# Four sign slots instead of two, two of them in another tensor, and ScalarE's program one chunk further ahead, in a two-layer graph network on one Trainium2 core

## The chip, the cores and the metric

The program runs on one core of a Trainium2 chip. The metric is the device time of one execution in microseconds (us). The kernel before took 1333.63 us, the median of three runs from 1329.81 to 1336.34.

## What is computed

There are 8192 nodes with 64 features each and a dense 8192 x 8192 adjacency of int32 zeros and ones. Layer 0 adds neighbours; layer 1 is a graph attention whose scores are a sum of a row term and a column term behind a leaky ReLU.

```python
h = relu(layernorm(x))
x = x + (adj == 1) @ h + h                    # layer 0
h = relu(layernorm(x))
wh = h @ weight_w
e = (wh @ a_src)[:, None] + (wh @ a_dst)[None, :]
e = leaky_relu(e, 0.01)
attention = softmax(where(adj > 0, e, -1e9), axis=1)
x = x + attention @ wh + bias                 # layer 1
```

## The kernel before, in words

The rows are cut into 64 tiles of 128, four tiles to a superblock, 16 superblocks. Layer 0 streams the adjacency once through SBUF, adds the neighbours on TensorE, and keeps the edges as packed bits in `words`. Layer 1 reads these bits alone. Since the exponential of a leaky ReLU of s + d is a product of a row factor and a column factor on each side of zero, layer 1 needs no exponential for each edge: it needs, for each edge, the sign of s + d, and two masked products with prepared columns (`gparts`, in three bf16 parts for each side).

Layer 1 goes by superblock s and chunk c, written (s,c): 16 source tiles against the superblock's 512 destination rows. A superblock has four chunks, 0 to 3; for the first 11 superblocks chunk 0 is computed already during layer 0 (the "pairs", with tensors `pair_edges` and `pair_sign`, their sums stored to `partial_sums`), and only chunks 1 to 3 are left. A chunk has two halves, h = 2c and 2c + 1. One chunk passes through the engines so:

- ScalarE, `signs`: eight activations for a half write the signs of s + d (L348) into a slot of `sign`. There are two slots, h % 2. Before a half it waits on `low_ready` until the split of two halves earlier has read its slot.
- VectorE, `edges_of` and `split`: eight instructions spread the packed bits into bytes (L356); for each half one instruction ANDs edges and signs (L380) and one XORs that out of the edges (L383). These are the two masks. A spread waits until TensorE has done the chunk two before.
- TensorE, `multiply1`: 128 matmuls for a chunk (64 for a half, L399; the last chunk L416) add both masks times `gparts` into PSUM. Superblocks alternate between two sets of four banks.
- At a superblock's end ScalarE's `copy_first` copies the first part of the sums out of PSUM (L1250), VectorE's `finish` adds the other two (L1306), the stored sums of chunk 0 for the first 11 superblocks (L1313), scales by row factors and divides (L1318 to L1336). The stored sums are loaded by SyncE and added up over their three parts by GpSimd in two instructions (L1458, L1461); GpSimd also adds the bias (L1467). `finish(s)` stands in VectorE's program behind chunk 3 of superblock s + 1 while that one has three chunks, behind its chunk 2 later, and the next superblock's first product waits for it.

Each engine runs its program in the order written; semaphores tie them. The program has two blocks. The first holds layer 0 and, at its end, the start of layer 1: the products of chunks (0,1), (0,2), (0,3) and (1,1), and the masks of (1,2). The second holds the rest; a flag that is read at its start chooses between this path and a general one. Between the blocks stands a barrier: every engine's part of the second block begins with a wait for a release that comes when all five have reached it. ScalarE's second block is a loop over superblocks whose body mixes the rest of the signs of s + 1, `copy_first(s)` and the first signs of s + 2. SyncE loads each superblock's row of s into one of two buffers `s_rows` when the signs of the superblock two before are done (L338).

Of the kernel before, what the change touches and what calls it, by code (L numbers as in the profile page):

```python
# [10 lines left out]
U16 = mybir.dt.uint16  # L11
# [7 lines left out]
def gnn_two_layers(  # L19
# [56 lines left out]
    def done(k):  # L76
        return k + HEAD

    ctx = ExitStack()
    with ctx:  # L80
        def sb(name, shape, dt):
            return ctx.enter_context(nc.sbuf_tensor(name, shape, dt))

        def sem(name):
            return ctx.enter_context(nc.semaphore(name))
# [24 lines left out]
        def region(lo, size, dt):  # L110
            return arena[:, lo:lo + size].bitcast(dt)
# [38 lines left out]
        sign = region(32 * KB, 8 * KB, I8).rearrange("p (s t i) -> p s t i", s=2, t=CT // 2)  # L150
        sums = region(52 * KB, SUP * 2 * DE * 4, F32).rearrange("p (b g d) -> p b g d", b=SUP, g=2)
        s_rows = region(40 * KB, 4 * KB, F32).rearrange("p (s i) -> p s i", s=2)
# [8 lines left out]
        pair_sign = sb("pair_sign", [P, 2, CT, 2 * P], I8)  # L161
# [24 lines left out]
        def wait_apart(eng, s, value):  # L186


            eng.wait_ge(s, value)
            eng.sem_inc(waited[eng.engine], 1)  # L190
# [112 lines left out]
        signs_ready, low_ready, masks_ready = sem("signs_ready"), sem("low_ready"), sem("masks_ready")  # L303
# [20 lines left out]
        HC = CT // 2  # L324
        NH = 2 * NCH
# [5 lines left out]
        def order(s, par, c, lo):  # L331

            if lo:
                return s * (NCH - 1) + c - 1, (par * (NCH - 1) + c - 1) % 2
            return s * NCH + c - NE, (c + NE) % 2

        def load_s(sp, s, par):
            sp.dma_start(s_rows[:, par, :], s_sups[s].broadcast_to([P, SUPW])).then_inc(s_in[par], 16)  # L338

        def signs(act, s, par, h, lo):  # L340

            v, _ = order(s, par, h // 2, lo)
            if h == 2 * lo:
                wait_apart(act, s_in[par], (s - par) * 8 + 16)
            wait_apart(act, low_ready, done(v * 2 + h % 2 + 1 - 2))
            for k in range(HC):
                t = h * HC + k
                last = nc.scalar.activation(sign[:, h % 2, k, :], s_rows[:, par, :],  # L348
                                            ACT.Sign, bias=d_col[:, t:t + 1])
            last.then_inc(signs_ready, 1)  # L350

# [17 lines left out]
        def split(dve, s, par, h, lo):  # L369

            v, slot = order(s, par, h // 2, lo)
            u, n2 = v * 2 + h % 2, HC * SUPW // 2
            part = slice((h % 2) * n2, (h % 2 + 1) * n2)
            e16 = edges[:, slot, :, :].rearrange("p t i -> p (t i)").bitcast(U16)[:, part]
            l16 = low[:, slot, :, :].rearrange("p t i -> p (t i)").bitcast(U16)[:, part]
            g16 = sign[:, h % 2, :, :].rearrange("p t i -> p (t i)").bitcast(U16)
            dve.wait_ge(edges_ready, v + 1)
            dve.wait_ge(signs_ready, done(u + 1))

            nc.vector.tensor_tensor(l16, e16, g16, ALU.bitwise_and).then_inc(low_ready, 1)  # L380
            dve.wait_ge(low_ready, done(u + 1))

            nc.vector.tensor_tensor(e16, e16, l16, ALU.bitwise_xor).then_inc(masks_ready, 1)  # L383
# [39 lines left out]
        with nc.Block() as block:  # L423
            @block.sync
            def _(sp):
                for k in range(2):
                    sp.dma_start(x_all[:, k].rearrange("p (s b) d -> p s (b d)", b=SUP),
                                 x_rows[:, k * (NS // 2):(k + 1) * (NS // 2), :]).then_inc(x_in[k], 16)

                def body(turn, pair=None):  # L430
                    for m in range(4 * NB):

                        if first(turn):
                            if m >= 4:
                                wait_early(sp, m // 2 - 2, m % 2)
                        else:
                            sp.wait_ge(clamped, done(turn * (4 * NB) + m + 1 - 4))
                        sp.dma_start(adj_in[:, m % 4, :],
                                     adj_rows[turn, m // 4, :, (m % 4) * QUART:(m % 4 + 1) * QUART]
                                     ).then_inc(adj_landed[m % 4], 16)  # L440
                turns(sp, body)

                for s in range(2):
                    sp.wait_ge(kept, done(T - 1 + s))
                    load_s(sp, s, s)
                sp.wait_ge(x1_stored, 16 * NS)
                sp.wait_ge(wh_stored, 16 * NS + 16)
                sp.wait_ge(s_stored, 16 * NS + 16)
# [402 lines left out]
            def _(act):  # L851
# [97 lines left out]
                def copy_s(sup):  # L949
                    act.wait_ge(s_turned, sup + 1)  # L950
                    act.wait_ge(s_stored, sup * 16 + 16)
                    nc.scalar.activation(s_row[:, :], psum[0:SUP, 6, 0:P], ACT.Copy).then_inc(s_copied, 1)
                    act.wait_ge(s_copied, done(sup + 1))
                    act.dma_start(s_blocks[sup], s_row[:, :]).then_inc(s_stored, 16)
# [47 lines left out]
                def body(turn, pair=None):  # L1002
                    sup = turn - 1
                    for r in range(2 * NB):
# [9 lines left out]
                        if last_turn(turn) and r == 6:  # L1014
                            signs(act, 0, 0, 2, 1)
                        if last_turn(turn) and r == 7:
                            copy_block(pair, 1, 0)
                            copy_block(pair, 1, 1)
                            signs(act, 0, 0, 3, 1)
# [58 lines left out]
                take_exps(NS - 1)  # L1078
                signs(act, 0, 0, 7, 1)
                copy_s(NS - 1)  # L1080
                for h in range(2, 6):
                    signs(act, 1, 1, h, 1)

            @block.gpsimd
# [92 lines left out]
        def superblocks(eng, body):  # L1177

            with eng.Fori(0, PAIRS1) as pair:
                for par in range(2):  # L1180
                    body(pair * 2 + par, par, 1, 1, 1)
            for s in range(2 * PAIRS1, 2 * PAIRS0):
                body(s, s % 2, lo_of(s), lo_of(s + 1), lo_of(s + 2))
            with eng.Fori(PAIRS0, NS // 2 - 1) as pair:
                for par in range(2):
                    body(pair * 2 + par, par, 0, 0, 0)
            body(NS - 2, 0, 0, 0, None)

        with nc.Block() as block:
# [50 lines left out]
            @block.scalar  # L1240
            def _(act):
                general = act.value_load(flag[0:1, 0:1], min_val=0, max_val=1)
                with act.If(general == 0):
                    def copy_first(s, par, lo):
                        v, _ = order(s, par, NCH - 1, lo)
                        act.wait_ge(chunk_done, done(v + 1))
                        act.wait_ge(rows_out, done(s))
                        src = psum[:, 4 * par:4 * par + SUP, 0:6 * DE].rearrange("p b (g c d) -> p b g c d", g=2, c=3)
                        for g in range(2):
                            last = nc.scalar.activation(sums[:, :, g, :], src[:, :, g, 0, :], ACT.Copy)  # L1250
                        last.then_inc(first_copied, 1)

                    def body(s, par, lo, lo1, lo2):


                        for h in range(2 * lo1 + 4, NH):
                            signs(act, s + 1, 1 - par, h, lo1)
                            if h == 2 * lo1 + 4:
                                copy_first(s, par, lo)
                        for h in range(2 * lo2, 2 * lo2 + 4) if lo2 is not None else ():  # L1260
                            signs(act, s + 2, par, h, lo2)

                    act.wait_ge(factors_in, 1)
                    nc.scalar.activation(factors, factors, ACT.Exp).then_inc(factors_ready, 1)
                    superblocks(act, body)
                    act.wait_ge(rows_out, done(NS - 1))
                    for b in range(SUP):
                        act.wait_ge(block_done, b + 1)
                        nc.scalar.activation(
                            sums[:, b, :, :], psum[:, 4 + b, 0:6 * DE].rearrange("p (g c d) -> p g c d", g=2, c=3)[:, :, 0, :],  # L1270
                            ACT.Copy).then_inc(first_copied, 1)
                with act.Else():
                    with act.Fori(0, T) as b:
                        act.wait_ge(gen_z, b + 1)
                        nc.scalar.activation(z_all, z_all, ACT.Exp).then_inc(gen_exp, 1)
# [223 lines left out]
```

## Time and profile before

| | |
|---|---|
| median of three runs | 1333.63 us (1329.81 to 1336.34) |
| the profiled execution | 1334.0 us, its span 1332.1 us |
| TensorE (PE) busy | 1223.4 us, 92% |
| weight loads (PEld) busy | 1198.0 us, 90% |
| VectorE (DVE) busy | 1098.4 us, 82% |
| ScalarE (ACT) busy | 924.2 us, 69% |
| GpSimd (POOL) busy | 175.4 us, 13% |
| layer 1's matmuls, L399 | 6656, 574.6 us busy, 11.3 us idle ahead of them, 8.8 of these until DVE L383 |
| signs, L348 | 848, 524.6 us busy, 44.9 us idle ahead of them, 43.1 until DVE L380 |
| splits, L380 and L383 | 106 each, 133.0 and 138.6 us busy |

Busy shares are means over two stages with different limits, so they say little alone: a wait counts where it delays the engine that sets the end. An idle time is charged to the instruction that ended it.

### The profile page before, as it was taken

What the parts mean: (1) busy time and instruction counts of PE and PEld (TensorE: products, weight loads), DVE (VectorE), ACT (ScalarE), POOL (GpSimd) and SP (SyncE); (2) the same over time, 40 slices, a digit from 0 to 9 for tenths busy, and PEclk for the clock granted to TensorE, in tenths of its full rate; (3) what the DMA queues carried; (4) which work ended last, traced back from release to release, by engine and by line L of the source; (5) the groups of instructions that cost most, each with busy time, mean ns of one, the idle gap of its engine ahead of it and who ended that gap; (6) DMA issues with size and microseconds to landing.
All of it is one profiled execution on the core that took longest, in us unless ns stands there. A gap on an engine that the chain in (4) does not pass through costs nothing. (4 is left out here: it accounts for less than half of the span.)

```text
span 1332.1 us, 43059 instructions
## 1 busy us (share of the span) xinstructions
PE 1223.4 (92%) x16749; PEld 1198.0 (90%) x16749; DVE 1098.4 (82%) x2299; ACT 924.2 (69%) x1979; POOL 175.4 (13%) x139
## 2 busy tenths in 40 slices
PE   0778878899999999999999998999999999999997
PEld 0778778889999999999999998999999999999997
DVE  7778887999999999999998668887777877677766
ACT  5524233556565756575657988999999999999891
POOL 3101110121021101210210421111111110000000
PEclk9989889999999999999999998999999999999999
DMA  9899999999999999999995011111111110000000
GB/s 346 302 420 403 422 420 410 393 402 398 414 405 417 410 406 402 407 414 403 410 408 198 6 65 41 41 40 40 40 42 42 47 36 21 9 18 17 10 1 10
DMA packets 61707, 304.20 MB, mean 228 GB/s; under 512 B 7536, under 2 KB 25392, under 8 KB 28848
## 3 DMA queue, kind: packets, MB, share of 16 engines
q1 hardware_dynamic: 47872, 287.73, 53.9%
q10 hardware_dynamic: 13744, 15.20, 3.2%
q8 instruction: 65, 1.06, 0.3%
q14 instruction: 26, 0.21, 0.0%
HBM read 287.76 MB, written 15.14 MB: 227 GB/s over the span
## 5 line engine op out<-in xcount | busy, mean ns | idle before, releaser
L399 PE MATMUL psum<-gparts,arena 128*128 128x195 bf16 x6656 | 574.6, 248 | 11.3 <-DVE arena L383 8.8
L399 PEld LDWEIGHTS psum<-gparts,arena 128*128 128x128 fp8e4 x6656 | 572.2, 98 | 13.2 <-issue 12.4
L348 ACT ACTIVATE arena<-arena,sd 128x512 int8<-128x512 f32 x848 | 524.6, 709 | 44.9 <-DVE arena L380 43.1
L731 PE MATMUL psum<-arena 128*128 128x192 bf16 x4096 | 374.4, 252 | 10.3 <-DVE arena L513 7.4
L731 PEld LDWEIGHTS psum<-arena 128*128 128x128 fp8e4 x4096 | 348.9, 100 | 15.2 <-issue 12.1
L500 DVE TENSOR_SCALAR arena<-arena 128x2048 fp8e4<-128x2048 int32 x246 | 305.0, 1263 | 42.8 <-DMA arena<-adj 41.6
L886 ACT ACTIVATE arena<-psum 128x512 uint16<-128x512 f32 x128 | 77.0, 602 | 221.6 <-PE psum L714 221.5
L714 PEld LDWEIGHTS psum<-pack,arena 128*128 128x128 fp8e4 x4096 | 116.4, 97 | 85.0 <-issue 84.4
L714 PE MATMUL psum<-pack,arena 128*128 128x16 bf16 x4096 | 121.5, 169 | 73.0 <-DVE arena L500 58.5
L356 DVE TENSOR_SCALAR arena<-words 128x512 uint16<-128x512 uint16 (+1 forms) x424 | 95.8, 299 | 96.6 <-PE psum L399 91.9
L380 DVE TENSOR_TENSOR arena<-arena 128x2048 uint16<-128x2048 uint16 x106 | 133.0, 1254 | 25.1 <-ACT arena L348 20.8
L513 DVE TENSOR_SCALAR arena<-arena 128x512 uint16<-128x512 uint16 x512 | 134.3, 325 | 10.0 <-ACT arena L886 5.9
L383 DVE TENSOR_TENSOR arena<-arena 128x2048 uint16<-128x2048 uint16 x106 | 138.6, 1307 | 3.6
L980 ACT ACTIVATE pair_sign<-psum,sd 128x256 int8<-128x256 f32 x352 | 133.9, 488 | 5.5 <-ACT gparts L997 5.5
L788 PE MATMUL psum<-gparts,pair_edges 128*128 128x195 bf16 x704 | 128.2, 247 | 3.5 <-DVE pair_edges L660 3.5
L788 PE MATMUL psum<-gparts,pair_sign 128*128 128x195 bf16 x704 | 128.4, 248 | 0.0
L1123 POOL TENSOR_TENSOR g_full<-arena 128x520 f32<-128x520 f32 x14 | 19.2, 1368 | 508.8 <-ACT arena L960 508.8
L788 PEld LDWEIGHTS psum<-gparts,pair_edges 128*128 128x128 fp8e4 x704 | 69.1, 98 | 5.7 <-issue 5.5
L788 PEld LDWEIGHTS psum<-gparts,pair_sign 128*128 128x128 fp8e4 x704 | 68.7, 98 | 0.4
L1458 POOL TENSOR_TENSOR arena<-arena 128x520 f32<-128x520 f32 x11 | 15.6, 1419 | 260.6 <-DMA arena<-partial_sums 235.3
L524 DVE SCALAR_TENSOR_TENSOR words<-arena 128x256 uint32 (+1 forms) x64 | 34.8, 543 | 8.0
L1133 POOL TENSOR_TENSOR gparts<-g_full,gparts 128x520 f32 (+1 forms) x14 | 36.9, 2635 | 30.4 <-ACT gparts L971 30.4
(135 smaller groups left out, 770.4 us busy)
## 6 DMA issues: line engine op xcount, KB each, us to landing
arena<-adj SPq DMA_DIRECT2D x256, 1024.0 KB, 8.4
partial_sums<-gparts ACTq DMA_DIRECT2D x44, 195.0 KB, 7.1
arena<-partial_sums SPq DMA_DIRECT2D x11, 780.0 KB, 4.4
arena<-s_row SPq DMA_DIRECT2D x16, 256.0 KB, 3.6
wh_rows<-arena ACTq DMA_DIRECT2D x16, 130.0 KB, 8.4
gparts<-x SPq DMA_DIRECT2D x2, 1024.0 KB, 8.2
arena<-x ACTq DMA_DIRECT2D x16, 128.0 KB, 11.7
x_rows<-arena ACTq DMA_DIRECT2D x16, 128.0 KB, 9.4
```

The lines of the kernel that those rows point to most:

```text
L348: last = nc.scalar.activation(sign[:, h % 2, k, :], s_rows[:, par, :], ACT.Sign, bias=d_col[:, t:t + 1])
L356: last = nc.vector.tensor_scalar(e16[m], w16, by, 0x4040, op, ALU.bitwise_and)
L380: nc.vector.tensor_tensor(l16, e16, g16, ALU.bitwise_and).then_inc(low_ready, 1)
L383: nc.vector.tensor_tensor(e16, e16, l16, ALU.bitwise_xor).then_inc(masks_ready, 1)
L399: last = nc.tensor.matmul(psum[:, 4 * par + b, g * 3 * DE:(g + 1) * 3 * DE], m[:, slot, (h % 2) * HC + k, b * P:(b + 1) * P].bitcast(FP8), ...
L500: nc.vector.tensor_scalar(clamped_adj[:, r % 2, q * HALF // 2:(q + 1) * HALF // 2, :].rearrange("p t i -> p (t i)"), adj_in[:, 2 * (r % 2) ...
L513: last = nc.vector.tensor_scalar(m16[:, :, k, :], words4[:, r % 4, :, :], 6 - 2 * k, 0x4040, ALU.logical_shift_left, ALU.bitwise_and)
L714: last = nc.tensor.matmul(psum[:, r % 2, t * W4:(t + 1) * W4], by_block[:, r % 2, t // SUP, t % SUP, :], pack4[:, :], start=True, stop=True)
L731: last = nc.tensor.matmul(psum[:, bank, 0:3 * D], m8[:, t, :], h_parts[:, tt, :, :].rearrange("p c d -> p (c d)"), start=False, stop=(tt = ...
L788: last = nc.tensor.matmul(psum[:, 2 + b, g * 3 * DE:(g + 1) * 3 * DE], m[:, t, b * P:(b + 1) * P].bitcast(FP8), gparts[:, t, g, :, :].rear ...
L886: nc.scalar.activation(words4[:, r % 4, :, :].rearrange("p t w -> p (t w)"), psum[:, r % 2, :], ACT.Copy, scale=-1.0, bias=float(ONES if i ...
L980: last = nc.scalar.activation(pair_sign[:, j, t, :], pair_s[:, j, :], ACT.Sign, bias=d_col[:, t:t + 1])
```

## The change

`signs` and `split` take their slot from a new function: of the chunks, every other one uses the two halves of `sign`, the others the two halves of `pair_sign`. A half waits for the split of four halves earlier. In block 1 ScalarE makes the signs of superblock 1 to its end, two halves more. In the loop of block 2 each body begins one chunk later and ends one chunk later, and `copy_first(s)` stands behind the last signs of s + 1 instead of behind a first half: that of chunk 3, or of chunk 2 where a superblock has four.

```diff
+        def sign_slot(slot, h):
+
+            if slot == 0:
+                return sign[:, h % 2, :, :]
+            return pair_sign[:, h % 2].rearrange("p t i -> p (t i)").rearrange("p (t i) -> p t i", t=HC)
...
-            v, _ = order(s, par, h // 2, lo)
+            v, slot = order(s, par, h // 2, lo)
             if h == 2 * lo:
                 wait_apart(act, s_in[par], (s - par) * 8 + 16)
-            wait_apart(act, low_ready, done(v * 2 + h % 2 + 1 - 2))
+            wait_apart(act, low_ready, done(v * 2 + h % 2 + 1 - 4))
             for k in range(HC):
                 t = h * HC + k
-                last = nc.scalar.activation(sign[:, h % 2, k, :], s_rows[:, par, :],
+                last = nc.scalar.activation(sign_slot(slot, h)[:, k, :], s_rows[:, par, :],
                                             ACT.Sign, bias=d_col[:, t:t + 1])
...
-            g16 = sign[:, h % 2, :, :].rearrange("p t i -> p (t i)").bitcast(U16)
+            g16 = sign_slot(slot, h).rearrange("p t i -> p (t i)").bitcast(U16)
...
-                for h in range(2, 6):
+                for h in range(2, 8):
                     signs(act, 1, 1, h, 1)
...
-                        for h in range(2 * lo1 + 4, NH):
+                        for h in range(2 * lo1 + 6, NH):
                             signs(act, s + 1, 1 - par, h, lo1)
-                            if h == 2 * lo1 + 4:
-                                copy_first(s, par, lo)
-                        for h in range(2 * lo2, 2 * lo2 + 4) if lo2 is not None else ():
+                        copy_first(s, par, lo)
+                        for h in range(2 * lo2, 2 * lo2 + 6) if lo2 is not None else ():
                             signs(act, s + 2, par, h, lo2)
```

The order of instructions changes on ScalarE alone; on the other engines only line numbers and one tensor's name differ. The first place is the end of ScalarE's block 1. Before, these are the signs of superblock 1, halves 2 to 5, up to the wait for the barrier (`arena` holds `sign` and `s_rows`):

```order
L348 ACTIVATE arena<-arena,sd 128x512 [waits s_in1,low_ready]
L348 ACTIVATE arena<-arena,sd 128x512 x7
L348 ACTIVATE arena<-arena,sd 128x512 [waits low_ready]
L348 ACTIVATE arena<-arena,sd 128x512 x7
L348 ACTIVATE arena<-arena,sd 128x512 [waits low_ready]
L348 ACTIVATE arena<-arena,sd 128x512 x7
L348 ACTIVATE arena<-arena,sd 128x512 [waits low_ready]
L348 ACTIVATE arena<-arena,sd 128x512 x7
L423 UNCONDITIONAL_BRANCH
L1240 UNCONDITIONAL_BRANCH [waits barrier_Pool_Activation_PE_DVE_SP_release]
```

With the change the same place, from half 3 on, reads:

```order
L354 ACTIVATE pair_sign<-arena,sd 128x512 [waits low_ready]
L354 ACTIVATE pair_sign<-arena,sd 128x512 x7
L354 ACTIVATE arena<-arena,sd 128x512 [waits low_ready]
L354 ACTIVATE arena<-arena,sd 128x512 x7
L354 ACTIVATE arena<-arena,sd 128x512 [waits low_ready]
L354 ACTIVATE arena<-arena,sd 128x512 x7
L354 ACTIVATE pair_sign<-arena,sd 128x512 [waits low_ready]
L354 ACTIVATE pair_sign<-arena,sd 128x512 x7
L354 ACTIVATE pair_sign<-arena,sd 128x512 [waits low_ready]
L354 ACTIVATE pair_sign<-arena,sd 128x512 x7
L429 UNCONDITIONAL_BRANCH
L1246 UNCONDITIONAL_BRANCH [waits barrier_Pool_Activation_PE_DVE_SP_release]
```

Sixteen activations, halves 6 and 7, moved from behind the barrier to ahead of it.

The second place is the start of ScalarE's block 2, in the loop's first body. Before, the signs of (1,3) stand around `copy_first(0)` (L1250):

```order
L348 ACTIVATE arena<-arena,sd 128x512 [waits low_ready]
L348 ACTIVATE arena<-arena,sd 128x512 x7
L1246 ISA
L1247 REGISTER_ALU [waits chunk_done]
L1250 ACTIVATE arena<-psum 128x4x65 [waits rows_out]
L1250 ACTIVATE arena<-psum 128x4x65
L189 REGISTER_ALU
L348 ACTIVATE arena<-arena,sd 128x512 [waits low_ready]
L348 ACTIVATE arena<-arena,sd 128x512 x7
L189 ISA
L189 ISA [waits s_in0]
L348 ACTIVATE arena<-arena,sd 128x512 [waits low_ready]
```

With the change `copy_first(0)` (now L1256) comes first and the signs of (2,1) follow:

```order
L1253 REGISTER_ALU [waits chunk_done]
L1256 ACTIVATE arena<-psum 128x4x65 [waits rows_out]
L1256 ACTIVATE arena<-psum 128x4x65
L189 ISA
L189 ISA [waits s_in0]
L354 ACTIVATE arena<-arena,sd 128x512 [waits low_ready]
L354 ACTIVATE arena<-arena,sd 128x512 x7
L189 REGISTER_ALU
L354 ACTIVATE arena<-arena,sd 128x512 [waits low_ready]
L354 ACTIVATE arena<-arena,sd 128x512 x7
```

The wait for the next row of s (`s_in0`) moved ahead of the block's first signs.

## Rows read from the trace of the kernel before

**Rows 1.** Stretch from (2,1) on: busy us of PE, PEld, DVE, ACT, POOL; clock; DMA.

```profile
807.10:1324.30 517.20, 517.11 (x6016) 516.47 (x6016) 397.47 (x796) 460.88 (x767) 41.38 (x32) 1.00 0.08 27
```

**Rows 2.** TensorE's timeline: start, length, line, count, idle time ahead and what ended it.

```profile
747.36 7.24 PE L399 MATMUL psum<-gparts,arena 128*128 128x195 bf16 x64 [2.17 <-DVE arena L383]
...
766.45 11.11 PE L399 MATMUL psum<-gparts,arena 128*128 128x195 bf16 x128 [0.41 <-DVE wh_mean L694]
779.66 22.05 PE L399 MATMUL psum<-gparts,arena 128*128 128x195 bf16 x256 [2.10 <-issue]
807.11 506.06 PE L399 MATMUL psum<-gparts,arena 128*128 128x195 bf16 x5888 [5.41 <-DVE arena L383]
```

**Rows 3.** Waits after 810 us: who for whom, us in total, times, longest.

```profile
DVE arena L356 <- PE psum L399: 91.9, 30, 4.3
...
ACT arena L348 <- DVE arena L380: 37.0, 21, 2.8
```

**Rows 4.** ScalarE's timeline, its last signs in block 1.

```profile
755.54 19.72 ACT L348 ACTIVATE arena<-arena,sd 128x512 int8<-128x512 f32 x32 [0.53 <-DVE arena L380]
```

**Rows 5.** VectorE's timeline around the barrier, to the stored sums in `finish(0)`.

```profile
775.36 1.23 DVE L380 TENSOR_TENSOR arena<-arena 128x2048 uint16<-128x2048 uint16 x1 [2.42 <-ACT arena L348]
776.62 1.23 DVE L383 TENSOR_TENSOR arena<-arena 128x2048 uint16<-128x2048 uint16 x1
779.37 0.20 DVE L1284 TENSOR_SCALAR arena<-sd 128x64 f32<-128x64 f32 x1 [1.52 <-issue]
...
779.79 1.71 DVE L356 TENSOR_SCALAR arena<-words 128x512 uint16 x8
785.10 1.23 DVE L380 TENSOR_TENSOR arena<-arena 128x2048 uint16<-128x2048 uint16 x1 [3.60 <-ACT arena L348]
...
790.54 1.23 DVE L380 TENSOR_TENSOR arena<-arena 128x2048 uint16<-128x2048 uint16 x1 [2.96 <-ACT arena L348]
...
793.75 1.55 DVE L1306 TENSOR_TENSOR arena<-arena,psum 128x260 f32<-128x260 f32 x4
795.44 1.68 DVE L1313 TENSOR_TENSOR arena<-arena 128x520 f32<-128x520 f32 x1
```

**Rows 6.** TensorE and its granted clock (PEclk, 1.00 is 2.4 GHz) in short stretches.

```profile
core 0: us, PE busy (x), PEclk, DMA share, GB/s
748.00:750.00 2.00, 2.00 (x15) 0.50 0.20 67
750.00:752.00 2.00, 2.00 (x21) 0.81 0.03 8
778.00:780.00 2.00, 0.34 (x4) 1.00 0.00 0
808.00:810.00 2.00, 2.00 (x14) 0.50 0.03 11
810.00:812.00 2.00, 2.00 (x15) 0.50 0.00 0
812.00:814.00 2.00, 2.00 (x25) 0.95 0.00 0
```

**Rows 7.** GpSimd's timeline around the barrier.

```profile
765.79 0.38 POOL L1165 PARTITION_ALL_REDUCE d_abs<-d_abs  x1 [5.72 <-issue]
791.46 1.29 POOL L1458 TENSOR_TENSOR arena<-arena 128x520 f32<-128x520 f32 x1 [25.29 <-issue]
792.92 1.88 POOL L1461 TENSOR_TENSOR arena<-arena 128x520 f32<-128x520 f32 x1 [0.18 <-POOL arena L1458]
...
796.74 1.34 POOL L1461 TENSOR_TENSOR arena<-arena 128x520 f32<-128x520 f32 x1 [0.18 <-POOL arena L1458]
```

**Rows 8.** GpSimd's configuration at L1458 and L1165: ns min/median/max, first and last start.

```profile
L1458 POOLq MODIFY_POOL_CONFIG  x10: 11/11/11, 784.0 to 1002.8; - x10
...
L1165 POOLq MODIFY_POOL_CONFIG  x2: 11/11/11, 760.0 to 760.0; - x2
```

**Rows 9.** DMA issues from 778 to 794 us: count, KB, us to landing.

```profile
arena<-s_row SPq DMA_DIRECT2D x1, 256.0 KB, 5.5
```

## The prediction

> **What bounds the kernel now.** I read the stages first, then TensorE's timeline, then what releases each wait. From 807.1 us to the last matmul TensorE is busy 517.11 of 517.20 us at a granted clock of 1.00 [rows 1], and the timeline shows it as one unbroken run of 5888 matmuls [rows 2]. In that stretch VectorE waits for TensorE (91.9 us in 30 waits) and ScalarE's signs wait for VectorE (37.0 us in 21) [rows 3]: both are ahead, so ScalarE's own waits there cost nothing. Layer 0 holds changed code only in its last turn. What ScalarE's lead can touch is thus the start of layer 1, and there two gaps of TensorE: 2.10 us at the barrier between the two program blocks, and 5.41 us ahead of chunk (2,1) at 807.11 [rows 2].
>
> The 5.41 us are a chain. After the barrier ScalarE does the signs of chunk (1,3); VectorE waits for them twice, 3.60 us at 785.10 and 2.96 us at 790.54; only then come `finish(0)` at 793.75, the spread of (2,1) and its first mask [rows 5]. The clock had fallen by then: it reads 0.50 from 808 to 812 and 0.95 from 812 to 814, that is half speed, 1.2 GHz, until about 812.2 [rows 6]. From 807.11 that is 5.1 us in which half the work was done, so the wait cost another 2.5 us.
>
> **The change, part by part.**
>
> *Addresses.* Two of four slots lie in `pair_sign`. Instruction count, shapes and types of ScalarE's signs and of VectorE's splits stay. The pairs' last product is copied (`copy_block`) ahead of the first sign that goes there. Cost 0.
>
> *Two more halves in block 1.* This is where a term appears. ScalarE's last 32 signs there run without a break from 755.54 for 19.72 us [rows 4], 0.616 us each. Sixteen more end at 755.54 + 48 x 0.616 = 785.1. They can't wait: what frees their slots are the two L380 of chunk (1,1), and VectorE, with those behind it, stood idle for 2.42 us ahead of 775.36, the last L380 of chunk (1,2) [rows 5]. Before, VectorE's 776.62 + 1.23 = 777.85 was the latest end of all engines (ScalarE 775.26, TensorE 766.45 + 11.11 = 777.56 [rows 2]) and set the barrier. Now ScalarE does, 7.27 us later. TensorE, VectorE, GpSimd and SyncE all stand at that barrier, with nothing to do: TensorE starts at 779.66 + 7.27 = 786.9, and the loads of the partial sums start 7.27 later too.
>
> *What the lead gives back.* The signs of (1,3) are there when block 2 begins, so VectorE's 3.60 and 2.96 us go: it starts at 779.37 + 7.27 = 786.64, spreads (1.71 us from 0.42 later), and four split instructions of 1.23 us end near 793.8; the sums' additions, 1.55 us, end at 795.3 [rows 5].
>
> *What is late next.* `finish(0)` then needs the partial sums that GpSimd adds up. Before, these were ready at 792.92 + 1.88 = 794.80, and L1313 that reads them began at 795.44: only 0.64 us of slack [rows 5, 7]. GpSimd's start hangs on the barrier, not on ScalarE: its loads are issued after it; the configuration of the engine for L1458 stands at 784.0, when the first load is in, and the first addition starts 7.46 us later, 791.46. The same step ahead of L1165 took 765.79 - 760.0 = 5.8 us [rows 7, 8]. With 7.46 again, the sums are ready at 802.07 and L1313 starts at about 802.2: a shift of 6.7 us against 795.44. VectorE stands idle from 795.3 to 802.2, which eats both waits that went away. From L1313 on nothing changes: 807.11 - 795.44 = 11.67 us later TensorE gets (2,1), at 813.8. If VectorE's idleness lets GpSimd's second addition run in 1.34 us, as one did, instead of 1.88 [rows 7], the shift is 6.1; the second call took 1.34, but I take 1.88, the row of this same step. Both ends stay in the range.
>
> The Trainium skill bears on the first of these (GPSIMD Engine Reference, Instruction dispatch): the first call of freshly loaded code pays about 6 us, measured there as 5.95 from the configuration instruction on. By that the start would come 1.5 us sooner, and the sum would be 1337.6; this trace shows 7.46 here and 5.8 at the other place, so it agrees with the one and not with the other.
>
> *TensorE's clock.* It stands idle from 777.56 to 786.9 and its clock will fall: after 5.41 us it had fallen and cost 2.5. That lies inside its two chunks (22.05 us [rows 2]) which now end between 809.0 and 811.5, ahead of 813.8 either way: hidden, and it shortens the second wait to 2.3 to 4.8 us. After 2.10 us idle the clock stayed at 1.00 over 778 to 780. After the wait of 2.17 us that ended at 747.36 [rows 2] it read 0.50, then 0.81 over 750 to 752: half speed to about 750.8, 3.4 us long, 1.7 us lost [rows 6]. So the second wait costs 0 to 1.7, at most the old 2.5. I take 0.9, the middle of the two nearest rows.
>
> *Lead inside the loop.* ScalarE's next chunk waits for its row of s, loaded in 5.5 us behind the partial sums [rows 9]; it has until VectorE's split at about 811, and needs 9.9 us from about 794. Hidden; if it came 7 us later it would be the next wait. `copy_first` now stands behind one or two more halves, some 5 us each, on ScalarE; VectorE needs it only after its next chunk. Hidden by TensorE's 11 us a chunk. After 813.8 TensorE is saturated as before.
>
> **Sum**, against the profiled execution's 1334.0 us (1332.1 span and 1.9 around it; 0.4 above the median 1333.63): +6.7 for the later start of (2,1), -2.5 for the clock lost before, +0.9 for that lost now: 1339.1, rounded to 1339.
>
> **The rivals.** A measurement of this kernel can tell about 0.5% from no change, which puts the edges at 1327.0 and 1340.3.
>
> 1. *Slower: the second wait drops the clock as the first did.* For it: a wait of 4.8 us (if the first fall was cheap) is near the 5.41 that cost 2.5. Against it: the cheaper the first fall, the longer the second wait, so the two don't add. Price: 1334.0 + 6.7 - 2.5 + 2.5 = 1340.7, and it decides from about 2.1 us lost after the second wait, or from 1.2 us more in GpSimd's start.
>
> 2. *GpSimd's code is in after 5.8 us, as at L1165.* Then the start of (2,1) shifts by 5.0, to 812.1. The second wait is 0.6 to 3.1 us and the clock may hold: 1334.0 + 5.0 - 2.5 = 1336.5. For it: the 7.46 us lay beside the loads of the sums, and VectorE now stands idle; against it: those loads still stand there. The Trainium skill (SBUF — State Buffer, Who interferes with whom) says that a VectorE instruction with two SBUF inputs and a GpSimd instruction that reads block each other in order of issue. By that rule the idle VectorE would spare GpSimd 0.5 us, which is inside this case; the trace's 1.34 and 1.88 allow it and don't prove it.
>
> 3. *The barrier is not moved, or the change buys what it is named for.* If ScalarE's extra halves did not hold the barrier, VectorE's two waits would go, and L1313 would still wait for 794.80: gain 0.6 us, 1333.4. Only if GpSimd were early as well would the whole gap go: 1334.0 - 5.41 - 2.5 = 1326.1. Against it: every engine's next block begins with a wait for the barrier's release.
>
> **How the numbers follow.** My forecast, 1336.5 to 1340.3 around 1339, gets 0.45; rival 1, at 1340.3 and above, 0.33; rival 2, below 1336.5 and above the old time, 0.17; rival 3 0.05, of which 0.03 reach the gain. So faster 0.03, same 0.64, slower 0.33. Low: 1335.0, between rival 2 and no change; high: 1342.0, rival 1 with 1.2 us more on GpSimd's path. The runs of the kernel before spread by 6.5 us, as large as the effect.
>
> **What the profile after would show.** ScalarE's last run of block 1 has 48 signs and ends near 785.1; TensorE's gap at the barrier is about 9.4 us instead of 2.10; VectorE's L380 no longer waits for ScalarE after it, but L1313 waits about 7 us for GpSimd's L1461; TensorE's gap ahead of (2,1) is 2 to 5 us; then one run of matmuls. A barrier gap of 2 us, no wait at L1313, or TensorE gaps after 820 us would make the prediction wrong.

## The result, and the profile after

The changed kernel takes 1335.16 us (median of 10 runs, 1332.65 to 1337.31) against 1331.7 us of the kernel before in as many runs; the ratio is 1.0027 with a 95% interval of 1.0014 to 1.0040. It is slower by 3.5 us, in the direction of the forecast and by well under what was forecast. The profiled execution took 1335.65 us, its span 1333.9.

Layer 0 ends some microseconds earlier or later in each execution, so below I also use "layer 1's length": from the first matmul of layer 1 to the end of the span. It is 1332.1 - 725.74 = 606.4 us before and 1333.9 - 724.33 = 609.6 after, 3.2 more. The rest of the 3.5 is within what runs vary.

TensorE's timeline of the changed kernel, to be read against [rows 2] (L405 was L399):

```profile
724.33 5.64 PE L405 MATMUL psum<-gparts,arena 128*128 128x195 bf16 x64
...
765.03 11.12 PE L405 MATMUL psum<-gparts,arena 128*128 128x195 bf16 x128 [0.41 <-DVE wh_mean L700]
785.43 24.43 PE L405 MATMUL psum<-gparts,arena 128*128 128x195 bf16 x256 [9.28 <-issue]
811.33 503.67 PE L405 MATMUL psum<-gparts,arena 128*128 128x195 bf16 x5888 [1.47 <-DVE arena L389]
```

The gap at the barrier is 9.28 us where it was 2.10; the 256 matmuls behind it take 24.43 where they took 22.05; the gap ahead of (2,1) is 1.47 where it was 5.41; and the long run is shorter, 503.67 against 506.06. All four changes are at the start of block 2. The timelines of ScalarE, VectorE and GpSimd there show why, against [rows 4, 5, 7]:

```profile
773.75 9.89 ACT L354 ACTIVATE pair_sign<-arena,sd 128x512 int8<-128x512 f32 x16
785.48 0.31 ACT L1269 ACTIVATE arena<-arena 128x128 f32<-128x128 f32 x1 [1.84 <-DVE arena L1290]
785.74 0.67 ACT L1256 ACTIVATE arena<-psum 128x260 f32<-128x260 f32 x2
793.26 9.91 ACT L354 ACTIVATE arena<-arena,sd 128x512 int8<-128x512 f32 x16 [6.85 <-DMA arena<-s_row]
```

```profile
775.21 1.22 DVE L389 TENSOR_TENSOR arena<-arena 128x2048 uint16<-128x2048 uint16 x1
785.14 0.20 DVE L1289 TENSOR_SCALAR arena<-sd 128x64 f32<-128x64 f32 x1 [8.71 <-issue]
...
791.08 1.23 DVE L389 TENSOR_TENSOR arena<-arena 128x2048 uint16<-128x2048 uint16 x1
792.22 1.55 DVE L1311 TENSOR_TENSOR arena<-arena,psum 128x260 f32<-128x260 f32 x4
799.30 1.20 DVE L1318 TENSOR_TENSOR arena<-arena 128x520 f32<-128x520 f32 x1 [5.53 <-POOL arena L1466]
800.68 2.36 DVE L1323 TENSOR_TENSOR arena<-arena 128x260 f32<-128x260 f32 x2 [0.18 <-DVE arena L1318]
803.08 0.84 DVE L1328 TENSOR_TENSOR arena<-arena 128x260 f32<-128x260 f32 x1
```

```profile
796.87 1.10 POOL L1463 TENSOR_TENSOR arena<-arena 128x520 f32<-128x520 f32 x1 [32.15 <-issue]
798.15 1.12 POOL L1466 TENSOR_TENSOR arena<-arena 128x520 f32<-128x520 f32 x1 [0.18 <-POOL arena L1463]
```

ScalarE's last signs of block 1 end at 783.64, VectorE's work there at 776.43: ScalarE sets the barrier. Behind it VectorE's masks no longer wait for signs, but L1318, the instruction of `finish(0)` that reads the stored sums (L1313 before), waits 5.53 us for GpSimd's L1466. The wait moved from one engine to another. TensorE's clock in the same stretch, against [rows 6]:

```profile
779.00:781.00 2.00, 0.00 (x0) 0.81 0.00 0
785.00:787.00 2.00, 1.57 (x10) 0.50 0.60 112
...
789.00:791.00 2.00, 2.00 (x18) 0.63 1.07 427
811.00:813.00 2.00, 1.67 (x20) 1.00 0.52 189
```

It falls to 1.2 GHz during the 9.28 us of idleness and costs the 2.38 us by which the 256 matmuls are longer; behind the 1.47 us it stays at 2.4 GHz. After 815 us TensorE waits for nobody, as before, and the waits of the others look like [rows 3]; ScalarE's are merely split over two tensors (31.5 us in 18 waits against 37.0 in 21):

```profile
DVE arena L362 <- PE psum L405: 93.4, 30, 4.3
...
ACT arena L354 <- DVE arena L386: 19.9, 11, 2.8
ACT pair_sign L354 <- DVE arena L386: 11.6, 7, 2.8
```

### The profile page after: what moved, and what is told of

It reads as the page before. It is cut to its first block and busy times, and to the rows that moved or that the text cites. A ratio compares the mean times of both kernels' runs of the same rounds, so it can differ in the third digit from the quotient of the medians.

```text
span 1333.9 us, 43055 instructions
## 1 busy us (share of the span) xinstructions
PE 1219.6 (91%) x16749; PEld 1194.9 (90%) x16749; DVE 1094.5 (82%) x2299; ACT 923.7 (69%) x1979; POOL 174.4 (13%) x139
## 5 line engine op out<-in xcount | busy, mean ns | idle before, releaser
L405 PE MATMUL psum<-gparts,arena 128*128 128x195 bf16 x6656 | 574.6, 248 | 14.6 <-issue 9.3
L405 PEld LDWEIGHTS psum<-gparts,arena 128*128 128x128 fp8e4 x6656 | 572.3, 98 | 16.4 <-issue 15.6
L506 DVE TENSOR_SCALAR arena<-arena 128x2048 fp8e4<-128x2048 int32 x246 | 305.1, 1264 | 42.4 <-DMA arena<-adj 40.7
L354 ACT ACTIVATE arena<-arena,sd 128x512 int8<-128x512 f32 x432 | 267.7, 710 | 27.9 <-DVE arena L386 19.9
L354 ACT ACTIVATE pair_sign<-arena,sd 128x512 int8<-128x512 f32 x416 | 257.6, 709 | 12.8 <-DVE arena L386 12.1
L389 DVE TENSOR_TENSOR arena<-arena 128x2048 uint16<-128x2048 uint16 x106 | 137.7, 1299 | 3.6
L386 DVE TENSOR_TENSOR arena<-arena 128x2048 uint16<-128x2048 uint16 x54 | 68.4, 1267 | 8.5 <-ACT arena L354 6.3
L386 DVE TENSOR_TENSOR arena<-arena,pair_sign 128x2048 uint16<-128x2048 uint16 x52 | 64.5, 1240 | 8.6 <-ACT pair_sign L354 6.4
```

The lines of the kernel that those rows point to most:

```text
L354: last = nc.scalar.activation(sign_slot(slot, h)[:, k, :], s_rows[:, par, :], ACT.Sign, bias=d_col[:, t:t + 1])
L405: last = nc.tensor.matmul(psum[:, 4 * par + b, g * 3 * DE:(g + 1) * 3 * DE], m[:, slot, (h % 2) * HC + k, b * P:(b + 1) * P].bitcast(FP8), ...
L506: nc.vector.tensor_scalar(clamped_adj[:, r % 2, q * HALF // 2:(q + 1) * HALF // 2, :].rearrange("p t i -> p (t i)"), adj_in[:, 2 * (r % 2) ...
```

## The experiments

The theory: two more halves of signs hold the barrier for 7.2 us; the lead gives back what VectorE waited for signs, up to the point where GpSimd's sums are late; in the loop slots and lead are worth nothing. The rival: slots or lead cost or gain in the loop. The times are ratios to the kernel before on the same chip, with intervals; gaps are TensorE's. The last column is the part of layer 1's length from TensorE's start behind the barrier to the end.

| kernel | ratio | layer 1's first matmul, span | layer 1's length | gap at barrier | gap ahead of (2,1) | behind the barrier |
|---|---|---|---|---|---|---|
| before | 1 | 725.74, 1332.1 | 606.4 | 2.10 | 5.41 | 552.4 |
| changed | 1.0027 (1.0014 to 1.0040) | 724.33, 1333.9 | 609.6 | 9.28 | 1.47 | 548.5 |
| slots alone | 1.0010 (0.9997 to 1.0022) | 728.74, 1335.3 | 606.6 | 2.27 | 3.75 | 551.4 |
| lead behind the barrier | 0.9999 (0.9987 to 1.0011) | 728.21, 1333.2 | 605.0 | 2.10 | 4.97 | 551.1 |
| hold alone | 1.0049 (1.0033 to 1.0065) | 731.24, 1344.8 | 613.6 | 9.56 | 4.03 | 551.2 |
| GpSimd's code early | 1.0017 (1.0004 to 1.0029) | 730.08, 1338.1 | 608.0 | 9.48 | none | 545.7 |
| finish cut, before | 0.9958 (0.9942 to 0.9974) | 727.53, 1326.9 | 599.4 | 1.81 | 0.65 | 545.8 |
| finish cut, changed | 1.0015 (1.0004 to 1.0027) | 729.66, 1336.3 | 606.6 | 8.61 | none | 546.2 |
| finish cut, lead behind the barrier | 0.9941 (0.9924 to 0.9959) | 725.13, 1324.1 | 599.0 | 1.83 | none | 545.3 |

Each length is that of one execution, and block 1 varies by itself. Slots alone and the lead behind the barrier have the same program there; yet from layer 1's first matmul to that of (1,1) one took 41.75 us and the other 40.70, since behind the same wait the clock fell for longer (64 matmuls in 8.48 us against 7.26). Hold alone and GpSimd's code early have the long fall too (41.74 and 41.69 us), all others 40.7. So 1.0 us or a little more of these three lengths is not the work of their edits, and the last column, which leaves it out, is the safer one to compare.

**Slots alone.** The changed kernel with ScalarE's old order:

```diff
-                for h in range(2, 8):
+                for h in range(2, 6):
                     signs(act, 1, 1, h, 1)
```

and the old body of the loop. Expected: 

> Four slots, ScalarE's program in the order of the kernel before. Measured from layer 1's first matmul (L399 or its new line) to the end of the span, which leaves layer 0's spread out: before 606.4 us, changed kernel 609.6. Theory (the barrier held by two more halves is the whole cost, and the slots are worth nothing): 606.4 within 0.5, barrier gap 2.1 us, gap ahead of (2,1) 5.4 us, ratio 1.000. Rival (the slots, in another tensor, cost or gain by themselves in the loop): 3 us away from it, to either side.

Measured: 606.6, as expected, though with the long fall in block 1; behind the barrier it is 551.4, where three executions of the kernel before gave 551.2 to 552.8. VectorE waits for the signs of (1,3) again, 3.60 and 2.95 us. The gap ahead of (2,1) is shorter than 5.41 only since the clock fell this time and the 256 matmuls took 23.55 us. The slots cost and bring nothing that shows.

```profile
750.35 8.48 PE L405 MATMUL psum<-gparts,arena 128*128 128x195 bf16 x64 [2.15 <-DVE arena L389]
...
783.88 23.55 PE L405 MATMUL psum<-gparts,arena 128*128 128x195 bf16 x256 [2.27 <-issue]
811.18 505.17 PE L405 MATMUL psum<-gparts,arena 128*128 128x195 bf16 x5888 [3.75 <-DVE arena L389]
```

**Lead behind the barrier.** The changed loop and slots, with the two halves at the start of block 2:

```diff
-                for h in range(2, 8):
+                for h in range(2, 6):
                     signs(act, 1, 1, h, 1)
...
+                    for h in range(6, 8):
+                        signs(act, 1, 1, h, 1)
                     superblocks(act, body)
```

Expected: 

> The changed kernel, but the signs of (1,3), halves 6 and 7 of superblock 1, stand at the start of ScalarE's block 2 instead of at the end of block 1; loop and slots as changed, so ScalarE is a chunk ahead in the loop. Theory: the barrier comes when it did before, VectorE waits for ScalarE twice again, 606.0 from layer 1's first matmul to the end (0.5 less than before, since copy_first no longer stands between the two halves), ratio 1.000. Rival (the lead costs in the loop, or copy_first is late there): near the 609.6 of the changed kernel.

Measured: no change in the ratio, 605.0, which is 1.0 less than expected and within 0.1 of the shortest of the three executions of the kernel before. With the same lead in the loop, all of the loss is gone: the place of sixteen activations makes it. The rival falls. VectorE waits for the signs of (1,3) again, 3.44 and 2.41 us.

```profile
749.81 7.26 PE L405 MATMUL psum<-gparts,arena 128*128 128x195 bf16 x64 [2.15 <-DVE arena L389]
...
782.13 22.05 PE L405 MATMUL psum<-gparts,arena 128*128 128x195 bf16 x256 [2.10 <-issue]
809.15 505.14 PE L405 MATMUL psum<-gparts,arena 128*128 128x195 bf16 x5888 [4.97 <-DVE arena L389]
```

**Hold alone.** The kernel before, with sixteen signs more that nobody reads:

```diff
                 for h in range(2, 6):
                     signs(act, 1, 1, h, 1)
+                for h in range(6, 8):
+                    spare = pair_sign[:, h % 2].rearrange("p t i -> p (t i)").rearrange("p (t i) -> p t i", t=HC)
+                    for k in range(HC):
+                        nc.scalar.activation(spare[:, k, :], s_rows[:, 1, :], ACT.Sign,
+                                             bias=d_col[:, h * HC + k:h * HC + k + 1])
```

Expected: 

> The kernel before, with 16 idle signs (into memory that nobody reads) at the end of ScalarE's block 1: the barrier is held as in the changed kernel, and nothing is given back. Theory: barrier gap 9.3 us, VectorE's two waits for the signs of (1,3) still there, (2,1) 7.2 us later than before, a gap ahead of it of about 3 us, 611 to 614 us from layer 1's first matmul to the end; the changed kernel's lead gives back 2 to 4 us of that. Rival (the barrier's delay hides): 606.4, or no more than the changed kernel's 609.6.

Measured: 613.6, slower by 0.49%. Layer 1 is 7.2 us longer than before, but part of that is the long fall in block 1. Slots alone has the same fall and no hold: against it TensorE starts (793.65 - 731.24) - (783.88 - 728.74) = 7.27 us later behind the barrier, which is the hold. What the changed kernel's lead gives back is best read behind the barrier: 551.2 - 548.5 = 2.7 us. The whole lengths, 613.6 - 609.6 = 4.0, count the fall with it; the ratios, 0.49% and 0.27%, are 2.9 us apart. TensorE's and VectorE's timelines show both waits at once:

```profile
793.65 23.33 PE L399 MATMUL psum<-gparts,arena 128*128 128x195 bf16 x256 [9.56 <-issue]
821.01 504.92 PE L399 MATMUL psum<-gparts,arena 128*128 128x195 bf16 x5888 [4.03 <-DVE arena L383]
```

```profile
799.00 1.22 DVE L380 TENSOR_TENSOR arena<-arena 128x2048 uint16<-128x2048 uint16 x1 [3.61 <-ACT arena L348]
...
804.44 1.23 DVE L380 TENSOR_TENSOR arena<-arena 128x2048 uint16<-128x2048 uint16 x1 [2.95 <-ACT arena L348]
```

**GpSimd's code early.** The changed kernel, with an addition of spent values ahead of the barrier:

```diff
                 nc.gpsimd.partition_all_reduce(d_abs[:, 1:2], d_abs[:, 0:1], P, RMAX).then_inc(d_all_ready, 1)
+                nc.gpsimd.tensor_tensor(g_full[:, 0], g_full[:, 0], g_full[:, 1], ALU.add)
```

Expected: 

> The changed kernel, with one more GpSimd addition (of values that nobody reads any more) behind the reduction over partitions, so that the code for additions is loaded ahead of the barrier. Theory: GpSimd's first addition of block 2 starts some 5 us after VectorE's first instruction there instead of 11.7, finish(0) no longer waits at the stored sums, TensorE's gap of 1.47 us ahead of (2,1) goes, 608.1 us from layer 1's first matmul to the end. Rival (that gap has another cause, VectorE's own length of finish and masks): the gap stays, 609.6.

Measured: 608.0. That is the expected length, but with the long fall in block 1; behind the barrier it is 545.7 against the changed kernel's 548.5, so the gain is some 2.7 us and not 1.5, as the fall of the clock at the barrier cost less in this execution (526.84 us for the 6144 matmuls, there 24.43 + 503.67 = 528.10). The ratios alone (1.0017 and 1.0027, their intervals overlap) would not show it. GpSimd's timeline shows the 6.97 us that I take for the load of code ahead of the barrier, and the first addition 4.61 us after VectorE's start at 792.08; VectorE's L1319 no longer waits, and TensorE runs through from the barrier to the last chunk. What held the changed kernel's (2,1) was GpSimd.

```profile
777.48 1.57 POOL L1172 TENSOR_TENSOR g_full<-g_full 128x260 f32<-128x260 f32 x1 [6.97 <-issue]
796.69 1.11 POOL L1464 TENSOR_TENSOR arena<-arena 128x520 f32<-128x520 f32 x1 [17.64 <-DMA arena<-partial_sums]
```

```profile
802.55 0.70 DVE L1319 TENSOR_TENSOR arena<-arena 128x520 f32<-128x520 f32 x1
```

```profile
792.36 526.84 PE L405 MATMUL psum<-gparts,arena 128*128 128x195 bf16 x6144 [9.48 <-issue]
```

**Finish cut in two**, three kernels. The additions out of PSUM, on which the next product waits, stay; all behind them goes behind the next chunk's masks:

```diff
...
-                        for c in range(lo1 + 2, NCH):
-                            chunk(dve, s + 1, 1 - par, c, lo1)
-                            if c == lo1 + 2:
-                                finish(s, par, lo)
-                        for c in range(lo2, lo2 + 2) if lo2 is not None else ():
-                            chunk(dve, s + 2, par, c, lo2)
+                        todo = [(s + 1, 1 - par, c, lo1) for c in range(lo1 + 2, NCH)]
+                        if lo2 is not None:
+                            todo += [(s + 2, par, c, lo2) for c in range(lo2, lo2 + 2)]
+                        for n, one in enumerate(todo):
+                            chunk(dve, *one)
+                            if n < 2:
+                                finish(s, par, lo, stages=(n,))
```

In the kernel before: 

> The kernel before, two slots and its order on ScalarE, with finish(s) on VectorE cut in two: the additions out of PSUM stay where they are, the rest (stored sums, scaling, division) comes behind the next chunk's masks. Theory (what TensorE waits for ahead of (2,1) is that rest of finish(0) in VectorE's program, not ScalarE's lead): the gap of 5.4 us goes and its 2.5 us of low clock with it, 598.5 us from layer 1's first matmul to the end, ratio 0.994. Rival 1 (ScalarE with two slots is what is late): the gap stays, above 604. Rival 2 (the rest of finish makes the chunk behind it late in each superblock): gaps of TensorE inside the loop, ratio 1.00 or above.

Measured: faster by 0.42%, 599.4; gaps of 0.65 and 0.28 us are left. Ahead of the first, VectorE's spread beside GpSimd's additions took 3.91 us in place of 1.71.

```profile
797.17 3.91 DVE L356 TENSOR_SCALAR arena<-words 128x512 uint16 x8 [0.38 <-DVE arena L1307]
```

```profile
781.15 22.05 PE L399 MATMUL psum<-gparts,arena 128*128 128x195 bf16 x256 [1.81 <-issue]
803.85 11.12 PE L399 MATMUL psum<-gparts,arena 128*128 128x195 bf16 x128 [0.65 <-DVE arena L383]
815.25 492.71 PE L399 MATMUL psum<-gparts,arena 128*128 128x195 bf16 x5760 [0.28 <-DVE arena L383]
```

With two slots and no lead, most of the gap that the change aimed at goes: what was in TensorE's way was the rest of `finish(0)` in VectorE's program.

In the changed kernel: 

> The changed kernel with finish(s) cut in two in the same way. Theory: TensorE's gap of 1.47 us ahead of (2,1) goes, the 7.2 us at the barrier and 2.4 us of low clock behind it stay: 608.1 us from layer 1's first matmul to the end, ratio 1.001. Rival (GpSimd's sums still hold it): 609.6.

Measured: 606.6, 1.5 less than expected. The gap ahead of (2,1) is gone as expected. Of the 1.5, 0.7 come from block 1, where the clock did not fall this time: ScalarE's last signs ended 58.64 us after layer 1's first matmul, in the changed kernel 59.31. The other 0.8 come from behind the barrier, where the fall of the clock cost less: the 6144 matmuls took 527.32 us, in the changed kernel 528.10. From the start behind the barrier to the end it is 1336.3 - 790.10 = 546.2 us, the changed kernel's 1333.9 - 785.43 = 548.5. The barrier's loss stays.

```profile
790.10 527.32 PE L405 MATMUL psum<-gparts,arena 128*128 128x195 bf16 x6144 [8.61 <-issue]
```

With the lead behind the barrier: 

> Four slots and ScalarE a chunk ahead in the loop, the halves of (1,3) behind the barrier, and finish(s) cut in two. Theory: as with two slots and the cut, 598.5 us from layer 1's first matmul to the end, ratio 0.994; the lead adds nothing. Rival (with the cut, ScalarE becomes the late one, and the lead pays): 2 us or more less than with two slots.

Measured: faster by 0.59%, 599.0. The intervals of this and of the two-slot kernel overlap and the lengths differ by 0.4 us, so the lead adds nothing that shows. It is the fastest kernel of the study, and like the two-slot one it beats both kernels.

```profile
778.77 33.26 PE L405 MATMUL psum<-gparts,arena 128*128 128x195 bf16 x384 [1.83 <-issue]
812.33 492.70 PE L405 MATMUL psum<-gparts,arena 128*128 128x195 bf16 x5760 [0.29 <-DVE arena L389]
```

**Each kernel twice more**, one execution each, to see which of the terms repeat. Of the kernel before: 

> The kernel before once more, one profiled execution, to see what of its layer 1 varies. Theory (TensorE's clock falls at different points of the same waits): the gaps ahead of (2,1) end at the same distance from VectorE's first instruction of block 2, 27.7 us, but the matmuls behind a wait take more or less time from one execution to the next; 604 to 608 us from layer 1's first matmul to the end. Rival (layer 1 repeats itself): 606.4 within 0.3.

> As the one ahead of it, a third execution of the kernel before: 604 to 608 us, or by the rival 606.4 within 0.3.

Of the changed one: 

> The changed kernel once more, one profiled execution. Theory: (2,1) starts 26 to 27 us after VectorE's first instruction of block 2, GpSimd's first addition 11.5 to 12.1 us after it; the wait ahead of (2,1) is 0.5 to 3 us and may or may not be followed by matmuls at half speed; 607 to 611 us from layer 1's first matmul to the end. Rival: 609.6 within 0.3.

> As the one ahead of it, a third execution of the changed kernel: 607 to 611 us, or by the rival 609.6 within 0.3.

Measured: before 1332.4 - 725.67 = 606.7 and 1335.0 - 729.90 = 605.1, after 1337.1 - 728.25 = 608.9 and 1336.0 - 726.45 = 609.6. With the first executions the means are 606.1 and 609.4, 3.3 us apart; behind the barrier it is 551.2 to 552.8 before and 548.4 to 548.6 after. The rival (each length repeats within 0.3) falls. From VectorE's first instruction of block 2 to (2,1) it takes 27.74, 27.72 and 27.58 us before, 26.19, 26.14 and 26.38 after. GpSimd's two additions took 1.10 to 1.12 us each in all three executions of the changed kernel, 1.29 to 1.71 and 1.88 to 1.89 in those of the kernel before. The long run behind (2,1), one row of each further execution:

```profile
807.00 506.36 PE L399 MATMUL psum<-gparts,arena 128*128 128x195 bf16 x5888 [5.39 <-DVE arena L383]
```

```profile
811.13 505.03 PE L399 MATMUL psum<-gparts,arena 128*128 128x195 bf16 x5888 [5.25 <-DVE arena L383]
```

```profile
814.55 503.65 PE L405 MATMUL psum<-gparts,arena 128*128 128x195 bf16 x5888 [1.87 <-DVE arena L389]
```

```profile
813.50 503.67 PE L405 MATMUL psum<-gparts,arena 128*128 128x195 bf16 x5888 [1.81 <-DVE arena L389]
```

## Why the prediction was right in its mechanism and wrong in its size

- **What bounds the kernel: right.** After (2,1) nothing that shows is won or lost by ScalarE's lead: the lead behind the barrier has it in the loop and takes 605.0, the kernel before 605.1 to 606.7.
- **The barrier: right.** Forecast 7.27 us later; from layer 1's first matmul to the start behind the barrier it took 53.92 and takes 61.10, 7.18 more. The hold alone shows it by itself, with 7.27 against slots alone.
- **What the lead gives back: right.** VectorE's masks of (1,3) end 7.2 us after its start, as forecast (793.8 - 786.64, measured 792.31 - 785.14), and the two waits for signs are gone. The row of s was late on ScalarE, 6.85 us, and hidden, as said.
- **What is late next: right in place, too large in size.** L1318 waits for GpSimd, 5.53 us and not about 7. The step that failed is the term +6.7 for the later start of (2,1), above all "I take 1.88, the row of this same step": the additions took 1.10 and 1.12 us, where I had put 1.29 and 1.88, and GpSimd started 11.73 us after VectorE instead of 12.09. L1318 thus starts 14.16 us after VectorE's start and not 15.6. From there to (2,1) it took 12.03 us and not 11.67, so part of that went back: L1318 was shorter, 1.20 us for 1.68, but L1323 and L1328 beside GpSimd's next additions took 2.36 and 0.84 us, where before, as L1318 and L1323, they took 1.95 and 0.43. The start of (2,1) shifted by 5.6, not by 6.7, and the gap ahead of it, 1.47 us, lies below the 2 to 5 that I had named.

```profile
797.30 1.95 DVE L1318 TENSOR_TENSOR arena<-arena 128x260 f32<-128x260 f32 x2 [0.18 <-DVE arena L1313]
799.28 0.43 DVE L1323 TENSOR_TENSOR arena<-arena 128x260 f32<-128x260 f32 x1
```

- **The two rules that I had drawn on.** By the Trainium skill (SBUF — State Buffer, Who interferes with whom), of a VectorE instruction with two SBUF inputs and a GpSimd instruction that reads SBUF, the one issued second waits for the first. The traces agree: beside a busy VectorE L1461 took 1.88 to 1.89 us, beside an idle one, as L1466, 1.11 to 1.12, in three executions each; I should have let the idleness that I had forecast myself decide. The 5.95 us of the Trainium skill (GPSIMD Engine Reference, Instruction dispatch) were not seen: from the configuration at 789.7 to 796.87 it was 7.17, and 6.8 to 7.5 in the six executions of the two kernels.

```profile
L1463 POOLq MODIFY_POOL_CONFIG  x10: 11/11/11, 789.7 to 1004.8; - x10
```

- **TensorE's clock: right where hidden, too dear where it counts.** The fall at the barrier cost 2.38 us inside the two chunks (1.94 and 2.23 in the two other executions). The second step that failed is "I take 0.9": the second wait was 1.47 to 1.87 us in three executions and cost nothing, as the long run behind it took 503.65 to 503.67 us in all of them. The refund was 506.06 - 503.67 = 2.4 here; over three executions of each 505.8 - 503.7 = 2.2.
- **The sum.** Forecast +6.7 - 2.5 + 0.9 = +5.1; measured +5.6 - 2.4 + 0.0 = +3.2, which is the difference of the two lengths. The base added more than either of these two misses: the profiled execution's 1334.0 lies 2.3 us above the later median of 1331.7, so 1339 stood 7.3 us above that median and the measured time 3.5. That 1335.16 still lies within the range, by 0.2 us, is luck: its low end of 1335.0 had been set for other causes.
- **The rivals.** Rival 1, a second fall of the clock, came in none of the three executions. Rival 2 names about the right time, 1336.5, by a cause that did not happen: the first addition came 7.17 us behind the configuration, not 5.8. What it says beside that did happen: the idle VectorE spared GpSimd's L1466 0.8 us. By the terms of the sum it stands at 5.0 - 2.5 = +2.5, the measured change at +3.2. Rival 3 did not happen, and no run shows what it would have been: in the lead behind the barrier the barrier is back in its place, but VectorE waits for signs again.

The cause is settled; what stays open is why GpSimd's first addition starts 11.67 to 12.09 us after VectorE in the six executions of the two kernels, and up to 12.57 in the others where nothing loads its code early.

## What to carry to other kernels

Before giving an engine work in advance, look for the next point at which all engines meet: work that is free on its own engine is on everybody's path ahead of a barrier. When a wait goes, follow the waiting engine to its next input and read how much slack that one had; here it was 0.64 us. And what stands between the wait and the bound engine in program order may be cheaper to move than the wait: cutting `finish` in two was worth 0.4 to 0.6% where the barrier was not held, the lead nothing that shows.

## What the runs showed of the hardware that was not expected

The same wait can cost the matmuls behind it nothing or 2.8 us. Ahead of the second half of chunk (0,2), TensorE waited 2.15 to 2.18 us in all of the executions above, and the 64 matmuls behind it took 5.63 us in three of them, the others from 6.88 to 8.48, as the clock fell or did not. Not all of it reaches the end: after 5.63 us TensorE waited another 1.43 to 1.47 us for GpSimd's L1158, so up to 7.26 us (1,1) came no later, and only 8.41 to 8.48 us delayed it, by 1.0. One execution can't price such a wait.

The first ordinary addition on GpSimd behind the reduction over partitions came late in every kernel: 7.46 and 7.17 us behind the configuration with the transfers of the sums beside it, and in the kernel with the code loaded early, with no such transfer, still after 6.97 us of idleness. I read this as a load of code; no run leaves the reduction out, so that it needs the reduction isn't shown.
